# Attention over an adjacency mask on 8 cores: values of two key tiles in one run, a third slot of exponentials, the second mask on GpSimd, Wo loaded later

## The chip, the cores and the metric

One Trainium2 chip, 8 cores. Each core works on its own two of the 16 batches and nothing is exchanged. The time is device microseconds of the slowest of the 8 cores. PE is TensorE, PEld its weight loads, DVE is VectorE, ACT is ScalarE, POOL is GpSimd, and SP is the engine that here only issues DMAs. A name with a q behind it (SPq, ACTq) is an engine's queue of DMA issues.

## The reference, cut to what matters

```python
h = jnp.maximum(_layernorm(x), 0.0)                 # x: (16, 512, 512)
q, k, v = heads(h @ Wq + bq), heads(h @ Wk + bk), heads(h @ Wv + bv)   # 16 heads of 32
scores = einsum('bhqd,bhkd->bhqk', q, k) / sqrt(32)
scores = where(adj[:, None] == 0, -inf, scores)     # adj: (16, 512, 512) int32
out = einsum('bhqk,bhkd->bhqd', softmax(scores), v)
return x + (out.reshape(b, s, 512) @ Wo + bo)
```

## The kernel before

A core has two batches (b) of 512 rows; heads are taken in four groups (g) of four, so there are eight groups u = 4b + g, 0 to 7, which follow each other without a break. Inside a group the 512 keys are four tiles, the slots s = 0 to 3. Accuracy is kept by splitting each operand into a high part and a low part (names with hi and lo).

For each slot TensorE computes the scores of four heads (`score`, L1071 puts the mask into a bank, L1072 adds the product), ScalarE takes the exponential (L683) into `probs[:, s % 2]`, and TensorE multiplies by the values (`values`, L1097). GpSimd adds the exponentials of the four slots (L545, L552) and TensorE reduces these sums over the keys (`sums`, L1106). There are two banks for scores, so score j+2 waits for exponential j. Beside this, TensorE computes for the next group the raw scores whose row maxima VectorE takes (`maximum`, L1041 and L805, through three banks), and one "work item" or more for each slot: "q" and "k" are projections for the group after the next, "v" and "w" values, "h" transposes of the normalised rows, "b" transposes of the mask, "m" the transpose of the 16 maxima, "o" the output product, "d" the sums.

The dependence that sets when a group can begin runs through the queue of SP. In slot 1 the k item is computed; VectorE writes its low part (L815); SP then issues 12 DMAs that build a stack for a later group (L422) and, behind them in the same queue, the two rows of maxima `top_hi` and `top_lo` (L431), which come from the m item of slot 3. The first score of the next group waits for both rows (`rows_in`), and its first maximum for the stack. In what follows "the k low part" is the write of L815 in slot 1, and "the rows" are these two DMAs. For the very first group the rows are issued by ScalarE's queue (L666).

In slot 1 the order on VectorE is: maxima, then `refine` (L837, L841, the reciprocal of the previous group's sums, which waits for ScalarE's L639 and L699, and these for the sums on TensorE), two maxima, then the k low part.

`values` stands, before, once in each slot: after score 3 of slot s > 0 for tile s - 1, and after score 3 of slot 0 for tile 3 of the group before. `steps_of` is the order that all engines share; `MAX_SHARE` says how many maxima a slot has.

## Time and profile before

| | before |
|---|---|
| median of 3 runs | 260.98 us (260.68 to 261.60) |
| profiled execution, time | 262.22 us |
| its span on the slowest core (core 5) | 260.4 us; the eight spans are 252.9 to 260.4 us |
| TensorE busy | 238.8 us (92%) |
| VectorE busy | 168.0 us (65%) |
| ScalarE busy | 149.1 us (57%) |
| GpSimd busy | 138.6 us (53%) |
| granted TensorE clock, core 5 | 9 or more tenths in 38 of 40 slices; 5 in the eighth (45.6 to 52.1 us), 7 in the 37th |

The profile is one execution; its own time is 1.24 us above the median, and 1.8 us of it lie outside the span of the slowest core. A busy share of 92% says how long TensorE had a matmul in it, not that every wait of it is short: the waits at the starts of groups are in the rows below.

### The profile page before, as it was taken

What the parts mean: (1) busy time and instruction counts of PE and PEld (TensorE: products, weight loads), DVE (VectorE), ACT (ScalarE), POOL (GpSimd) and SP (SyncE); (2) the same over time, 40 slices, a digit from 0 to 9 for tenths busy, and PEclk for the clock granted to TensorE, in tenths of its full rate; (3) what the DMA queues carried; (4) which work ended last, traced back from release to release, by engine and by line L of the source; (5) the groups of instructions that cost most, each with busy time, mean ns of one, the idle gap of its engine ahead of it and who ended that gap; (6) DMA issues with size and microseconds to landing.
All of it is one profiled execution on the core that took longest, in us unless ns stands there. A gap on an engine that the chain in (4) does not pass through costs nothing.

```text
span 260.4 us, 3920 instructions; the slowest of 8 cores (252.9 to 260.4 us)
## 1 busy us (share of the span) xinstructions
PE 238.8 (92%) x1227; PEld 144.0 (55%) x1227; DVE 168.0 (65%) x381; ACT 149.1 (57%) x262; POOL 138.6 (53%) x110
## 2 busy tenths in 40 slices
PE   7789996889899989988999999999987999898995
PEld 7678774564356535634556556665634465522563
DVE  2785980367678936779874076807788577677444
ACT  1555026365467646846886778476945475774630
POOL 4347300636944990599276807682698166962100
PEclk9999999599999999999999999999999999997999
DMA  7995898502700465054008200559246101110004
GB/s 153 295 317 155 173 210 192 166 0 65 179 4 0 108 145 158 0 137 110 1 0 193 55 0 0 130 120 240 81 107 142 40 0 43 43 40 0 0 3 161
DMA packets 15132, 25.82 MB, mean 99 GB/s; under 512 B 2428, under 2 KB 2696, under 8 KB 15112
## 3 DMA queue, kind: packets, MB, share of 16 engines
q1 hardware_dynamic: 15024, 25.55, 38.7%
q8 instruction: 10, 0.16, 0.3%
q14 instruction: 10, 0.08, 0.2%
q10 hardware_dynamic: 88, 0.02, 0.0%
HBM read 10.75 MB, written 2.10 MB: 49 GB/s over the span
## 4 chain that ended last, share of the span: by engine, by line
PE 47%; SPq 12%; ACT 11%; DMA 9%; DVE 9%; issue 8%; POOL 2%; ACTq 0%; DVEq 0%; POOLq 0%
PE work L989 14%; SPq L422 9%; PE value L1097 7%; PE score L1072 6%; PE max L1041 6%; DMA prob_sum<-in_L_gnn_Wv_dram 5%; DMA stacks<-top_lo 4%; ACT probs L683 4%; PE score L1071 4%; DVE max L805 3%; PE work L1106 2%; POOL wv_lo L559 2%; PE max L1091 2%; DVE work L837 2%; ACT recip L699 1%
## 5 line engine op out<-in xcount | busy, mean ns | idle before, releaser
L805 DVE CUSTOM_DVE_ANT_0 max<-max,mask_q 128x512 f32<-128x512 f32 x128 | 86.8, 709 | 43.9 <-PE max L1041 43.3
L683 ACT ACTIVATE probs<-score 128x512 f32<-128x512 f32 x123 | 70.4, 597 | 52.0 <-PE score L1072 48.2
L552 POOL TENSOR_TENSOR prob_sum<-prob_sum,probs 128x512 f32<-128x512 f32 x49 | 63.6, 1327 | 9.9 <-ACT probs L683 9.6
L1072 PE MATMUL score<-stacks 98*128 98x512 f32 x123 | 62.3, 523 | 0.6 <-DVE score L870 0.5
L1041 PE MATMUL max<-stacks 96*128 96x512 f32 x128 | 52.9, 427 | 4.5 <-DMA stacks<-attn_hi 2.7
L545 POOL TENSOR_TENSOR prob_sum<-probs 128x512 f32<-128x512 f32 x28 | 35.8, 1299 | 38.2 <-ACT recip L639 27.5
L1041 PEld LDWEIGHTS max<-stacks 96*128 96x128 f32 x128 | 24.5, 193 | 24.3 <-DVE top L805 9.4
L1097 PE MATMUL value<-probs,v_sb 128*32 128x512 f32 x256 | 34.9, 618 | 0.0
L1071 PE MATMUL score<-mask_k,identb 128*128 128x512 bf16 x74 | 29.2, 395 | 4.8 <-DMA stacks<-top_lo 2.9
L1072 PEld LDWEIGHTS score<-stacks 98*128 98x128 f32 x123 | 24.4, 198 | 6.5 <-DVE score L870 2.9
L689 ACT CAST score<-mask_k 128x512 f32<-128x512 bf16 x40 | 23.7, 591 | 1.9
L1071 PEld LDWEIGHTS score<-mask_k,identb 128*128 128x128 bf16 x74 | 7.2, 97 | 27.8 <-issue 13.1
L805 DVE DVE_READ_ACCUMULATOR2_ANT top<- 128x1 f32 x128 | 18.0, 141 | 0.0
L624 ACT ACTIVATE parts<-work,bias_cols 128x512 fp32r<-128x512 f32 x14 | 9.6, 689 | 11.2 <-PE work L989 11.1
L528 POOL TENSOR_TENSOR attn_lo<-attn,attn_hi 128x512 fp32r<-128x512 f32 x4 | 5.3, 1326 | 16.7 <-ACT attn_hi L707 16.7
L559 POOL TENSOR_TENSOR wo_lo<-res,wo_hi 128x2048 fp32r<-128x2048 f32 x1 | 4.5, 4518 | 17.1 <-ACT wo_hi L614 17.1
L1097 PEld LDWEIGHTS value<-probs,v_sb 128*32 128x32 f32 x256 | 5.6, 110 | 12.9 <-issue 11.9
L522 POOL TENSOR_TENSOR attn<-attn,newton 128x512 f32<-128x512 f32 x7 | 10.0, 1430 | 4.4 <-DVE newton L841 4.4
L815 DVE SCALAR_TENSOR_TENSOR parts<-work,bias_cols,parts 128x512 fp32r<-128x512 f32 x14 | 10.4, 746 | 1.8 <-ACT parts L624 1.8
L635 ACT COPY v_sb<-work 128x512 f32<-128x512 f32 x7 | 4.1, 585 | 12.6 <-PE work L989 12.6
L822 DVE SCALAR_TENSOR_TENSOR top_lo<-work,top_hi 16x128 fp32r<-16x128 f32 x7 | 2.0, 279 | 13.6 <-ACT top_hi L632 13.6
L989 PE MATMUL work<-h_hi,wq_hi 128*128 128x512 f32 x28 | 8.2, 415 | 1.8 <-DVE h_lo L819 1.3
(147 smaller groups left out, 372.0 us busy)
## 6 DMA issues: line engine op xcount, KB each, us to landing
stacks<-parts SPq DMA_DIRECT2D x84, 128.0 KB, 2.3
x_sb<-in_x_dram SPq DMA_DIRECT2D x12, 256.0 KB, 4.7
stacks<-attn_hi SPq DMA_DIRECT2D x12, 128.0 KB, 7.3
probs<-in_L_gnn_Wq_dram SPq DMA_DIRECT2D x2, 512.0 KB, 8.0
probs<-in_L_gnn_Wk_dram SPq DMA_DIRECT2D x2, 512.0 KB, 10.4
res<-in_adj_dram SPq DMA_DIRECT2D x4, 256.0 KB, 10.9
prob_sum<-in_L_gnn_Wv_dram SPq DMA_DIRECT2D x1, 1024.0 KB, 13.6
res<-in_L_gnn_Wo_dram SPq DMA_DIRECT2D x1, 1024.0 KB, 11.6
```

The source lines that it names most:

```text
L422: sp.dma_start(stacks[DH * r:DH * (r + 1), slot, :, j, :].bitcast(F32), source[DH * j:DH * (j + 1), pair, :].bitcast(F32)).then_inc(first_ ...
L545: pool.tensor_tensor(prob_sum[:, j, :], probs[:, 0, j, :], probs[:, 1, j, :], ALU.add).then_inc(add_done, 1)
L552: pool.tensor_tensor(prob_sum[:, j, :], prob_sum[:, j, :], probs[:, s % 2, j, :], ALU.add).then_inc(add_done, 1)
L683: act.activation(probs[:, s % 2, j, :], score_bank_of(u, s, j)[:, :], ACT.Exp, scale=SCALE).then_inc(exp_done, 1)
L689: act.copy(score_bank[j % 2][:, :], mask_k[:, s, :]).then_inc(score_seeded, 1)
L805: dve.tensor_tensor_reduce(scores[:, :], scores[:, :], mask_q[:, t, :], 1.0, NEG_MAX, ALU.add, ALU.max, top[:, j * T + t:j * T + t + 1]).t ...
L815: dve.scalar_tensor_tensor(lo[kind], bank_[:, :], bias[kind][:, nth:nth + 1], hi[kind], ALU.add, ALU.subtract).then_inc(split_ready, 1)
L989: mm = pe.matmul(to[:, :], lhs, rhs, start=(n == 0), stop=(n == len(pairs) - 1))
L1041: pe.matmul(max_bank_of(phase, g, n)[:, :], q_stack[0:3 * DH, slot, j, t * P:(t + 1) * P], k_stack[0:3 * DH, slot, j, :], start=True, stop ...
L1071: pe.matmul(to[:, :], identb[:, :], mask_k[:, s, :], start=True, stop=False)
L1072: pe.matmul(to[:, :], k_stack[0:3 * DH + 2, slot, j, s * P:(s + 1) * P], q_stack[0:3 * DH + 2, slot, j, :], start=False, stop=True, skip_g ...
L1097: mm = pe.matmul(value_bank[DH * j:DH * (j + 1), :], v_sb[:, s, h * DH:(h + 1) * DH], probs[:, s % 2, j, :], start=(s == 0), stop=(s == T ...
```

## The change

It does six things.

1. `values` of two key tiles run together in groups 1 to 6: tiles 0 and 1 after score 0 of slot 2, tiles 2 and 3 after score 3 of slot 0 of the next group. Groups 0 and 7 keep the old places (the two tiles of group 6 move to slot 0 of group 7).
2. The exponentials of these groups go round three slots, `probs[:, 0]`, a third one "x", and `probs[:, 1]`. The x slot lies in `res` for batch 0 and in `x_sb` for batch 1, while these are empty.
3. GpSimd instead of VectorE converts the adjacency of batch 1 into the mask (`convert_mask`): two tiles ahead of its last adds of group 2, two at the start of group 3.
4. Wo and bo are loaded behind the first rows of maxima instead of between the first stacks. ScalarE makes `wo_hi` in four pieces in slot 2 of group 0, GpSimd makes `wo_lo` in four pieces at the start of group 1; the first exponential into the x slot (group 1, slot 1) waits for `wo_lo`, since Wo was loaded to `res`.
5. GpSimd instead of VectorE adds the bias to the last residual, which is loaded at the start of group 7 instead of group 5.
6. Small ones: `MAX_SHARE` moves one maximum from slot 1 to slot 2; the row `top_hi` is issued when it is ready, without waiting for `top_lo`; in a slot with an m item ScalarE makes `top_hi` ahead of the seed of the score bank.

```diff
-MAX_SHARE = [5, 7, 4, 0]
+MAX_SHARE = [5, 6, 5, 0]
...
+        def paired(u):
+            return 0 < u < B * G - 1
+        def slot_of(u, s):
+            return "0x1"[(u * T + s - T) % 3] if paired(u) else "01"[s % 2]
+        def exps(u, s, j):
+            slot = slot_of(u, s)
+            if slot == "x":
+                return (res if u < G else x_sb)[:, j, :]
+            return probs[:, int(slot), j, :]
...
             def maxima_rows(slot, count):
-                sp.wait_ge(split_ready, count)
-                for r, src in enumerate((top_hi, top_lo)):
+                for r, (src, ready) in enumerate(((top_hi, hi_ready), (top_lo, split_ready))):
+                    sp.wait_ge(ready, count)
...
+            def load_output_weights():
+                sp.wait_ge(mask_ready, T)
+                sp.dma_start(staged("o"), Wo.rearrange("(c p) n -> p c n", p=P)).then_inc(w_in["o"], DMA)
+                sp.dma_start(bo_all[:, :], bass.AP(tensor=bo.tensor, offset=bo.offset,
+                                                   ap=[[0, P], [1, D]])).then_inc(bo_in, DMA)
...
                                 sp.wait_ge(rows_in, 2 * DMA)
+                            if first:
+                                load_output_weights()
                             load_rows(b + 1)
...
+            def convert_mask(b, tiles):
+                pool.wait_ge(adj_in, b * (T * DMA) + T * DMA)
+                pool.wait_ge(max_done, b * (G * MAXIMA))
+                wait(pool, work_full, work_before(b - 1))
+                for t in tiles:
+                    pool.tensor_scalar(mask_q[:, t, :], adj_sb(b)[:, t, :], 0, MASKED, ALU.is_equal,
+                                       ALU.mult).then_inc(mask_ready, 1)
...
+                    if g == 3 and not last:
+                        convert_mask(b + 1, range(len(CONVERTED_FIRST), T))
+                    if (b, g) == OUTPUT_WEIGHTS_LO_AT:
+                        for c in range(C):
+                            output_weights_lo(c)
                     if g == 3:
                         attention_lo(u - 3, 0)
...
+                        if (g, s) == (2, 3) and not last:
+                            convert_mask(b + 1, CONVERTED_FIRST)
...
+            last_residual_bias(LAST_RESIDUAL_BIAS[0])
             normalise(B * G - 2, G - 2)
             attention_lo(B * G - 2, G - 2)
+            last_residual_bias(LAST_RESIDUAL_BIAS[1])
...
             def exponential(b, g, s, j):
+                held = held_before(u, s)
                 if j == 0:
-                    wait(act, value_done, u * T + (s - 1))
+                    if held is not None:
+                        act.wait_ge(value_done, held[0] * T + held[1] + 1)
+                    elif slot_of(u, s) == "x" and u < G:
+                        act.wait_ge(w_split["o"], C)
...
+                                if (b, g, s) == OUTPUT_WEIGHTS_AT:
+                                    act.wait_ge(w_in["o"], DMA)
+                                    act.copy(w_hi["o"][:, what, :], staged("o")[:, what, :]).then_inc(w_hi_done, 1)
...
-                if last and (g, s) in LAST_RESIDUAL_BIAS:
-                    dve.wait_ge(last_res_in, T * DMA)
-                    for t in LAST_RESIDUAL_BIAS[g, s]:
-                        dve.tensor_tensor(x_sb[:, t, :], x_sb[:, t, :], bo_all[:, :], ALU.add).then_inc(last_res_ready, 1)
-                    if (g, s) == (2, 3):
-                        convert_mask(b + 1)
...
-                                    if s > 0:
+                                    if s > 0 and not paired(u):
                                         values(b, g, s - 1)
-                                    elif u > 0:
-                                        values(b if g > 0 else b - 1, (g - 1) % 4, T - 1)
+                                    if s == 0 and u > 0:
+                                        for done in (T - 2, T - 1) if paired(u - 1) else (T - 1,):
+                                            values(b if g > 0 else b - 1, (g - 1) % 4, done)
+                                if paired(u) and (s, what) == (2, PAIR_AFTER):
+                                    values(b, g, 0)
+                                    values(b, g, 1)
```

On TensorE, the end of slot 0 and the start of slot 1 of group 2, before: `score0` and `score1` are the two score banks, `work1` takes the sums of group 1.

```order
L1072 MATMUL score0<-stacks 128x512
L1041 MATMUL max1<-stacks 128x512
L1072 MATMUL score1<-stacks 128x512
L1097 MATMUL value<-probs,v_sb 32x512 x4
L1106 MATMUL work1<-prob_sum,ones 32x512 x4
L1071 MATMUL score0<-mask_k,identb 128x512
L1072 MATMUL score0<-stacks 128x512
```

The same place in the changed kernel:

```order
L1143 MATMUL score0<-stacks 128x512
L1112 MATMUL max1<-stacks 128x512
L1143 MATMUL score1<-stacks 128x512
L1168 MATMUL value<-probs,v_sb 32x512 x8
L1177 MATMUL work1<-prob_sum,ones 32x512 x4
L1142 MATMUL score0<-mask_k,identb 128x512
L1143 MATMUL score0<-stacks 128x512
```

Ahead of the sums and of all of slot 1 stand the values of two tiles instead of one.

On TensorE, the end of slot 1 and the start of slot 2 of group 2, before:

```order
L1072 MATMUL score0<-stacks 128x512
L1041 MATMUL max0<-stacks 128x512
L1072 MATMUL score1<-stacks 128x512
L1097 MATMUL value<-probs,v_sb 32x512 x4
L1041 MATMUL max1<-stacks 128x512
L1041 MATMUL max2<-stacks 128x512
L1071 MATMUL score0<-mask_k,identb 128x512
L1072 MATMUL score0<-stacks 128x512
```

and in the changed kernel:

```order
L1143 MATMUL score0<-stacks 128x512
L1112 MATMUL max0<-stacks 128x512
L1143 MATMUL score1<-stacks 128x512
L1112 MATMUL max1<-stacks 128x512
L1142 MATMUL score0<-mask_k,identb 128x512
L1143 MATMUL score0<-stacks 128x512
L1168 MATMUL value<-res,v_sb 32x512 x4
L1168 MATMUL value<-probs,v_sb 32x512 x4
```

Between the last score of slot 1 and the first of slot 2, which needs a bank that an exponential empties, the values and one of two maxima are gone; the pair comes behind that score.

On GpSimd, from the last adds of group 0 to the first of group 1, before:

```order
L552 TENSOR_TENSOR prob_sum<-prob_sum,probs 128x512 x6
L516 TENSOR_TENSOR rstd<-var_eps,minus_half 128x4
L552 TENSOR_TENSOR prob_sum<-prob_sum,probs 128x512
L545 TENSOR_TENSOR prob_sum<-probs 128x512 x4
L552 TENSOR_TENSOR prob_sum<-prob_sum,probs 128x512 x7
```

and in the changed kernel:

```order
L592 TENSOR_TENSOR prob_sum<-prob_sum,probs 128x512 x6
L547 TENSOR_TENSOR rstd<-var_eps,minus_half 128x4
L592 TENSOR_TENSOR prob_sum<-prob_sum,probs 128x512
L622 TENSOR_TENSOR wo_lo<-res,wo_hi 128x512 x4
L585 TENSOR_TENSOR prob_sum<-probs,res 128x512 x4
L592 TENSOR_TENSOR prob_sum<-prob_sum,probs 128x512 x7
```

The four subtractions for `wo_lo` stand between the adds of the two groups, where one of the same total size stood ahead of the adds of group 0.

## Rows read from the trace of the kernel before

**Rows 1.** Span and mean granted TensorE clock, two of the eight cores.

```profile
core 4: 259.8 us, clock 0.987
core 5: 260.4 us, clock 0.980
```

**Rows 2.** Timeline of core 5: start us, duration us, engine, line.

```profile
41.64 1.56 ACTq L666 DMA_DIRECT2D stacks<-top_lo  x1
46.28 0.80 PE L1041 MATMUL max<-stacks 96*128 96x512 f32 x1 [2.72 <-DMA stacks<-attn_hi]
47.15 0.61 PE L1071 MATMUL score<-mask_k,identb 128*128 128x512 bf16 x1
```

**Rows 3.** The same places on core 4.

```profile
41.81 1.34 ACTq L666 DMA_DIRECT2D stacks<-top_lo  x1
46.10 0.39 PE L1071 MATMUL score<-mask_k,identb 128*128 128x512 bf16 x1
```

**Rows 4.** DMA issues: count, KB each, median us to landing.

```profile
stacks<-top_lo SPq DMA_DIRECT2D x7, 8.0 KB, 1.8
```

**Rows 5.** Timeline of core 5, TensorE, around values of group 5.

```profile
180.73 1.06 PE L1097 MATMUL value<-probs,v_sb 128*32 128x512 f32 x8
181.61 1.04 PE L1106 MATMUL work<-prob_sum,ones 128*32 128x512 f32 x8
188.03 1.06 PE L1097 MATMUL value<-probs,v_sb 128*32 128x512 f32 x8
189.03 0.88 PE L1041 MATMUL max<-stacks 96*128 96x512 f32 x2
```

**Rows 6.** Timeline of core 5, group 5; last row: end of group 2.

```profile
176.43 0.39 PE L1071 MATMUL score<-mask_k,identb 128*128 128x512 bf16 x1
189.86 0.75 DVE L815 SCALAR_TENSOR_TENSOR parts<-work,bias_cols,parts 128x512 fp32r<-128x512 f32 x1
190.63 8.87 SPq L422 DMA_DIRECT2D stacks<-parts  x12
202.00 0.39 PE L1071 MATMUL score<-mask_k,identb 128*128 128x512 bf16 x1 [1.52 <-DMA stacks<-top_lo]
121.02 0.50 PE L1041 MATMUL max<-stacks 96*128 96x512 f32 x1 [0.36 <-DMA stacks<-parts]
```

**Rows 7.** Timeline of core 5, start of group 1.

```profile
72.94 1.76 POOL L552 TENSOR_TENSOR prob_sum<-prob_sum,probs 128x512 f32<-128x512 f32 x1
79.21 0.60 ACT L683 ACTIVATE probs<-score 128x512 f32<-128x512 f32 x1 [1.54 <-PE score L1072]
```

**Rows 8.** Groups on GpSimd by form: xcount, busy us, mean ns.

```profile
L559 POOL TENSOR_TENSOR wo_lo<-res,wo_hi 128x2048 fp32r<-128x2048 f32 x1 | 4.5, 4518 | 17.1 <-ACT wo_hi L614 17.1
```

**Rows 9.** Timeline of core 5, group 3.

```profile
133.29 1.07 ACT L683 ACTIVATE probs<-score 128x512 f32<-128x512 f32 x2
133.30 1.07 PE L1097 MATMUL value<-probs,v_sb 128*32 128x512 f32 x8
148.35 1.20 PE L989 MATMUL work<-h_hi,wq_hi 128*128 128x512 f32 x4 [0.46 <-ACT mask_k L644]
```

**Rows 10.** VectorE line 795 by form: xcount, busy us, mean ns.

```profile
L795 DVE TENSOR_SCALAR mask_q<-x_sb 128x512 bf16<-128x512 int32 x4 | 5.6, 1466 | 0.0
L795 DVE TENSOR_SCALAR mask_q<-res 128x512 bf16<-128x512 int32 x4 | 1.8, 500 | 0.0
```

**Rows 11.** Timeline of core 5, GpSimd and ScalarE, start of group 3.

```profile
122.59 1.47 POOL L522 TENSOR_TENSOR attn<-attn,newton 128x512 f32<-128x512 f32 x1
126.94 0.73 ACT L704 ACTIVATE attn<-attn,bias_cols 128x512 f32<-128x512 f32 x1
```

**Rows 12.** Timeline of core 5, end of group 6.

```profile
223.03 0.26 ACT L632 ACTIVATE top_hi<-work 16x128 fp32r<-16x128 f32 x1
223.53 3.23 DVE L925 TENSOR_TENSOR x_sb<-x_sb,bo_all 128x512 f32<-128x512 f32 x2
227.73 0.39 PE L1071 MATMUL score<-mask_k,identb 128*128 128x512 bf16 x1 [1.17 <-DMA stacks<-top_lo]
```

More of the change, by code:

```diff
@@ L661, in _ @@
                 if kind == "m":
-                    act.wait_ge(split_ready, splits_before(0))
-                    for r, src in enumerate((top_hi, top_lo)):
+                    for r, (src, ready) in enumerate(((top_hi, hi_ready), (top_lo, split_ready))):
+                        act.wait_ge(ready, splits_before(0))
                         row = 3 * DH + r
@@ L730, in _ @@
                                 exponential(b, g, s, what)
+                                light = what == 0 and any(it[1] == "m" for it in items)
+                                if not light:
+                                    seed(b, g, s, what)
                                 if (b, g, s, what) == (B - 1, G - 1) + LAST_HI:
@@ L898, in _ @@
                 if n == CONVERT_AT:
-                    convert_mask(0)
+                    convert_mask()
                 products = list(PROLOGUE_MAXIMA.get(n, ()))
```

88 lines of the change are left out of this document (54 added, 34 removed).

## The prediction, made before the changed kernel was run

> **What bounds the kernel now.** I read the page first. TensorE is busy for 92% of the span, but the chain that ended last passes from it to ScalarE, VectorE and the queue of SP in every group, so the next view is the timeline around the starts of groups. What the reader is to see there, in group 5: the first score of the group starts at 176.43, VectorE writes the k low part at 189.86 (13.4 later), SP issues its 12 DMAs from 190.63 for 8.87 us, the two rows follow, and the first score of group 6 starts at 202.00, after TensorE has stood idle for 1.52 us for them [rows 6]. Group 2 ends in the same way: TensorE waits at 121.02 for a stack that comes from the same queue [rows 6]. So such a group is not as long as TensorE's work. It is as long as its part up to the k low part, plus the queue. Work of TensorE behind the k low part is free there; work ahead of it is not.
>
> The start shows the same thing. On core 5 ScalarE issues the row `top_lo` at 41.64; TensorE has stood idle for 2.72 us when it starts at 46.28, at half speed (0.80 us for a maximum), and the first score starts at 47.15 [rows 2]. On core 4 the issue stands at 41.81 and the score at 46.10 [rows 3]. A row needs 1.8 us to land where nothing is in its way [rows 4]; here it lands behind Wo.
>
> **The change part by part.**
>
> Wo behind the rows. The issue takes 0.60 us when nothing holds it, and the landing 1.8 [rows 4]: the first score could start at 41.64 + 0.6 + 1.8 = 44.0 on core 5 and at 44.2 on core 4. That is a gain of 3.1 and 1.9 us [rows 2, 3]. Core 5 also loses its idle time and, with it, the low clock that followed. Its mean granted clock is 0.980 over 260.4 us, about 5.2 us lost in all [rows 1]; about two thirds of that, 3.4, stand in the slices from 45.6 on.
>
> The price of it is in group 1. GpSimd finishes the adds of group 0 at 72.94 + 1.76 = 74.70; then come the four pieces of `wo_lo`, which as one took 4.5 [rows 7, 8]. So `wo_lo` is ready at 79.2 at the earliest. The exponential that now waits for it started at 79.21 [rows 7]. One maximum more in slot 2, behind the values, makes the m item, the statistics and so GpSimd's last add some 0.65 later (a VectorE maximum). Four instructions cost a little more than one. I take a wait of 1.1 us, between 0.6 and 1.7. It is on the path: the exponential, the two reciprocals and the k low part follow each other on ScalarE and VectorE, and the queue of SP behind them.
>
> The pairs. A run of values directly ahead of another narrow product costs 0.88 (180.73 to 181.61) and 1.00 ahead of a full-width one (188.03 to 189.03) [rows 5]. Twelve merges in six groups save 12 x 0.12 = 1.4 us of TensorE, a little more with the gap ahead of a run. Against it stands where the runs go. Ahead of the sums of groups 1 to 6 there are now two tiles instead of one, so everything from there to the k low part of the next group comes 0.88 later. Groups 2 and 5, which the queue ends, become 0.88 longer each. What TensorE saves behind the k low part becomes a longer wait for the rows. In group 1 the values ahead are those of group 0, not paired, so it has only the wait for `wo_lo`. Group 4 was close to even between queue and TensorE: I take +0.4, between -0.3 and +0.9.
>
> Group 3 ends on TensorE and ScalarE: the next group's first projection waits 0.46 us for a mask copy of ScalarE at 148.35 [rows 9]. Before score 3 of slot 3 there were the values of three tiles, now there are those of four: 0.88 - 2 x 0.12, some +0.65. The single runs also covered something. At 133.29 two exponentials run for 1.07, and beside them, 133.30 to 134.4, the values [rows 9]; the first score of slot 2 needs the bank which the first of them empties. Without the run TensorE waits there, some 0.3 us, and some 0.4 at the end of slot 2. So slot 3 comes about 1.3 later. The run that is missing behind its last score gives up to 1.1 of that back to TensorE, but the mask copies stand behind the last exponentials on ScalarE and come 1.3 later. I take +1.0, between 0 and 1.3.
>
> Group 6 ends with the rows too: `top_hi` at 223.03, and at 227.73 TensorE has waited 1.17 [rows 12]. Its m item comes 1.3 to 1.6 later by the same count, `top_hi` 0.6 earlier since a seed (0.59) no longer stands ahead of it: I take +0.8, between 0.2 and 1.2.
>
> The bias of the last residual took VectorE 3.23 us at 223.53 [rows 12], ahead of the seeds of group 7. Without it the seeds are early enough to take in most of the 0.88 of the pair of group 6: +0.1, between -0.4 and +0.7. On GpSimd it lies in idle time; if not, `normalise` of group 6 is late next.
>
> The mask on GpSimd. VectorE spent 4 x 1.466 = 5.9 us on it while GpSimd was busy, and 0.500 each alone [rows 10]. It gains nothing on the path: the k low part comes 13.4 us after the group's start in group 5 [rows 6], where there is no conversion, and no later in group 3. On GpSimd the four stand ahead of `normalise` of group 1, which ended at 122.59 + 1.47 = 124.1, while ScalarE took its result at 126.94 [rows 11]. With the 0.88 by which ScalarE comes later there is room for 3.8 us, 0.9 each, some more where ScalarE then had slack. I bound a conversion from below by 0.5 [rows 10] and from above by the 1.13 per 512 columns of a subtraction with two inputs [rows 8], and take 0.9, since it has one input; nothing is added for it, 0.5 us at the upper bound. The Trainium skill ("GPSIMD Engine Reference", section "4.1 Engine selection") calls one-input elementwise work on GpSimd roughly as fast as on VectorE and two-input work about twice as slow. By it a conversion would be near the 0.5 of [rows 10] and the sum the same; no row here shows it on GpSimd.
>
> The wo_hi pieces (four of about 0.5 in slot 2 of group 0) and the lighter waits of the third slot are costed at nothing: ScalarE has idle time there, and group 0 ends on the queue as well.
>
> The sum: 1.1 + 0.9 + 1.0 + 0.4 + 0.9 + 0.8 + 0.1 = 5.2 us more from the first score to the end. Core 4: 259.8 - 1.9 + 5.2 = 263.1. Core 5: 260.4 - 3.1 - 3.4 + 5.2 = 259.1 [rows 1]. The slowest of eight should be near core 4: 262.7 of span. The profiled execution lies 1.8 above its span and 1.24 above the median of the runs: 262.7 + 1.8 - 1.2 = 263.3; I say 263.2 us, 0.9% slower.
>
> **The rivals.**
>
> TensorE's own work sets the pace after all. For it: 92% busy, and idle times at the group starts of 1.5 us at most once the first is past. Against it: these idle times stand exactly behind the queue [rows 6]. It decides if the k low part does not come later by the 0.88, that is if it stays 13.4 us behind the first score. Then the merges give 1.4 to 2.6, the start 1.9 to 3.1, and the low clock of core 5 a part of its 3.4: about 256.5 us, faster.
>
> The clock. After the 2.72 us of idle time the clock of core 5 was at its lower level, 1.2 instead of 2.4 GHz [rows 2]. The wait at the start of group 2 would grow to about 3 us and that of group 6 from 1.52 to 2.6. If they bring the same, each costs 1.7 to 3.4 us on the cores that it meets, and the slowest core meets most: 266 us. After 1.52 us the scores ran at full speed [rows 6], so I leave it out of the sum. The Trainium skill ("TensorE: Matmul & The Clock Gate", "Part 1: The HAM clock gate (the "warmup" mystery)") says that the throttled state is the default and that activity releases it; by that rule longer waits are the danger of this change, and the trace at 46.28 agrees.
>
> The change cancels itself: half of my costs (2.6) against the gain of the start (1.9 to 3.1), no change, about 261.
>
> **How the numbers follow.** Slower by the path: 0.50; slower with the clock: 0.10; no change: 0.15; faster: 0.25. The low ends of my terms give 0.6 + 0.9 + 0 - 0.3 + 0.9 + 0.2 - 0.4 = 1.9 and so 259.9, the high ends 7.7 and 265.7; with the rivals the range is 257.2 to 266.5. The measurement tells about 0.3%, 0.8 us, from no change: faster 0.25, same 0.15, slower 0.60.
>
> **What the profile would show.** The first score of group 0 at about 44 on all cores. In group 1 an exponential of slot 1 that waits for `wo_lo`, about 1 us. The k low part of groups 2 to 5 at 14.2 to 14.3 us behind the group's first score instead of 13.4. Longer waits of TensorE for the rows at the starts of groups 2, 3, 6 and 7. GpSimd's four conversions at 0.5 to 1.1 us. I am wrong if the distance to the k low part stays 13.4, if the queue of SP is no longer what releases the groups, or if the conversions take 2 us and hold ScalarE (then +4 in group 3).

## The result, and the profile after

| | median (runs) | against the kernel before |
|---|---|---|
| before | 261.03 us (260.68 to 261.60, 4 runs) | |
| after | 267.44 us (266.03 to 268.11, 4 runs) | 1.0236, 95% interval 1.0190 to 1.0282 |

The forecast was 263.2 us, with a range of 257.2 to 266.5. The direction was right, and the time lies outside the range. In some executions the cores of a die run at a lower granted clock; such slow executions are left out of every ratio here, and not of the medians. The profiled execution took 266.03 us. Its spans:

```profile
core 2: 264.2 us, clock 0.981
core 4: 263.2 us, clock 0.986
core 5: 264.1 us, clock 0.981
```

Core 4 had been forecast at 263.1 and core 5 at 259.1 [rows 1]. That core 4 meets the forecast is chance, as the table below shows. The page of the changed kernel says first who lost and who gained work. These are its lines of busy time, with the granted clock in 40 slices behind them:

```profile
PE 235.0 (89%) x1227; PEld 145.4 (55%) x1227; DVE 160.3 (61%) x373; ACT 148.2 (56%) x265; POOL 151.1 (57%) x121
PEclk9999999999999999997979999999999799999999
PE 55%; ACT 10%; POOL 9%; DMA 7%; issue 7%; SPq 6%; DVE 4%; ACTq 0%; POOLq 0%; DVEq 0%
```

TensorE is busy for 3.8 us less than before (238.8, on core 5, at the same mean clock), VectorE 7.7 less, GpSimd 12.5 more, and the kernel is longer. GpSimd now holds 9% of the chain that ended last (2% before). The low clock of the start is gone, and there are three slices at 7 tenths: two in group 3 and one in group 6.

The view that decides is the length of each group. I read it from the timeline of all eight cores: from the first score of a group (the first matmul `score<-mask_k` behind the issue of `top_lo`) to the first score of the next, and for group 7 to the last matmul. The means over the cores, in us; with means the terms add up to the end:

| | first score | g0 | g1 | g2 | g3 | g4 | g5 | g6 | g7 | end |
|---|---|---|---|---|---|---|---|---|---|---|
| before | 46.2 | 23.7 | 25.9 | 24.4 | 27.9 | 26.8 | 25.3 | 25.6 | 28.6 | 254.3 |
| after | 44.1 | 23.1 | 25.2 | 25.3 | 34.8 | 26.7 | 26.6 | 25.8 | 28.6 | 260.2 |
| forecast of the difference | -1.9 to -3.1 | 0 | +1.1 | +0.9 | +1.0 | +0.4 | +0.9 | +0.8 | +0.1 | |
| measured difference | -2.1 | -0.6 | -0.8 | +0.9 | +6.9 | -0.1 | +1.3 | +0.3 | 0.0 | +5.9 |

One number stands out: group 3, by 6 us more than forecast. Here is its first half on core 2, engine by engine (start us, duration us, engine, line; in brackets the idle time before and what ended it). GpSimd first:

```profile
113.27 3.94 POOL L568 TENSOR_SCALAR mask_q<-x_sb 128x512 bf16<-128x512 int32 x2
117.29 4.18 POOL L592 TENSOR_TENSOR prob_sum<-prob_sum,res 128x512 f32<-128x512 f32 x3
121.55 3.92 POOL L568 TENSOR_SCALAR mask_q<-x_sb 128x512 bf16<-128x512 int32 x2
125.56 1.28 POOL L559 TENSOR_TENSOR attn_lo<-attn,attn_hi 128x512 fp32r<-128x512 f32 x1
126.79 1.28 POOL L553 TENSOR_TENSOR attn<-attn,newton 128x512 f32<-128x512 f32 x1
```

Then ScalarE, TensorE and VectorE of the same core:

```profile
128.11 0.72 ACT L774 ACTIVATE attn<-attn,bias_cols 128x512 f32<-128x512 f32 x1 [3.63 <-POOL attn L553]
116.81 0.50 PE L1112 MATMUL max<-stacks 96*128 96x512 f32 x1 [1.75 <-DMA stacks<-parts]
117.57 0.39 PE L1142 MATMUL score<-mask_k,identb 128*128 128x512 bf16 x1 [0.26 <-DMA stacks<-top_lo]
119.39 1.91 PE L1060 MATMUL work<-h_lo,wq_hi 128*128 128x512 f32 x4
123.41 1.07 PE L1168 MATMUL value<-probs,v_sb 128*32 128x512 f32 x8
124.29 1.04 PE L1168 MATMUL value<-res,v_sb 128*32 128x512 f32 x8
128.69 1.09 PE L1060 MATMUL work<-h_lo,wk_hi 128*128 128x512 f32 x4
132.87 0.47 PE L1143 MATMUL score<-stacks 98*128 98x512 f32 x1 [1.42 <-ACT score L759]
134.80 0.40 PE L1088 MATMUL work<-identb,mask_q 128*128 128x128 bf16 x4 [1.24 <-DVE newton L918]
135.57 3.58 PE L1168 MATMUL value<-probs,v_sb 128*32 128x512 f32 x16
117.49 0.70 DVE L882 CUSTOM_DVE_ANT_0 max<-max,mask_q 128x512 f32<-128x512 f32 x1 [4.55 <-PE max L1112]
135.91 0.74 DVE L892 SCALAR_TENSOR_TENSOR parts<-work,bias_cols,parts 128x512 fp32r<-128x512 f32 x1
```

Read the rows of GpSimd and ScalarE from top to bottom. Four conversions take 3.94 + 3.92 us where 3.6 had been forecast, so `normalise` ends at 128.07, 10.5 us behind the first score at 117.57, where on core 5 before it ended at 124.06, 2.4 behind it [rows 11]. ScalarE stands idle for 3.63 us for it, with the exponentials and the score banks' seeds queued behind. TensorE therefore waits 1.42 us for a seeded bank and 1.24 for the reciprocals. The k low part comes at 135.91, 18.3 us behind that score; in [rows 6] it was 13.4, and the forecast was 14.2 to 14.3. And the 16 `value` matmuls at 135.57 take 3.58 us where the 16 from 123.41 took 1.92: TensorE is at the lower of its two clock levels. It had been there once before in this group: the product at 119.39 takes 1.91 us where the like one at 128.69 takes 1.09. That first fall of the clock stands behind the wait of 1.75 us for a stack at 116.81, and ahead of every wait that the conversions caused. Cores 0 to 5 show one fall at each of the two places; on cores 6 and 7 the clock is low in one stretch of double length from 133.6 and 134.0. The windows view of group 3 on core 5 gives the two halves of the loss. Its columns are length, then busy time with count for PE, PEld, DVE, ACT and POOL, then granted clock, DMA share, GB/s. Changed kernel:

```profile
117.36:152.07 34.71, 30.72 (x145) 18.55 (x146) 15.47 (x38) 20.50 (x38) 26.55 (x20) 0.90 0.20 47
```

and the kernel before:

```profile
121.71:149.63 27.92, 27.35 (x146) 16.83 (x147) 15.80 (x39) 20.82 (x38) 18.75 (x15) 1.00 0.25 59
```

TensorE's busy time grew by 3.4 us with the same work: that is the clock (at 0.90 of the clock, some 3.4 of the 34.71 us are lost). Its idle time grew from 0.6 to 4.0: that is the wait.

Two more places, which answer to [rows 6, 7]. On core 5, GpSimd's `wo_lo` and the wait of the first exponential into the x slot:

```profile
68.96 5.19 POOL L622 TENSOR_TENSOR wo_lo<-res,wo_hi 128x512 fp32r<-128x512 f32 x4
74.19 0.60 ACT L750 ACTIVATE res<-score 128x512 f32<-128x512 f32 x1 [2.61 <-POOL wo_lo L622]
```

On core 2, TensorE at the start of group 6:

```profile
205.78 0.39 PE L1142 MATMUL score<-mask_k,identb 128*128 128x512 bf16 x1 [3.15 <-DMA stacks<-top_lo]
207.22 0.99 PE L1143 MATMUL score<-stacks 98*128 98x512 f32 x1
```

The exponential waits for `wo_lo` as forecast. At the start of group 6 TensorE stands idle for 3.15 us instead of 1.3 on this core, and 1.4 us later a score takes 0.99 where the one at full speed takes 0.58: the rival of the clock, at one of the places named for it.

### The profile page after: what moved, and what is told of

Its sections match the earlier page's. It is cut to its first block, busy times and chain, and to the rows that moved or that the text cites. A ratio compares the mean times of both kernels' runs of the same rounds, so it can differ in the third digit from the quotient of the medians.

```text
span 264.2 us, 3926 instructions; the slowest of 8 cores (262.5 to 264.2 us)
## 1 busy us (share of the span) xinstructions
PE 235.0 (89%) x1227; PEld 145.4 (55%) x1227; DVE 160.3 (61%) x373; ACT 148.2 (56%) x265; POOL 151.1 (57%) x121
## 4 chain that ended last, share of the span: by engine, by line
PE 55%; ACT 10%; POOL 9%; DMA 7%; issue 7%; SPq 6%; DVE 4%; ACTq 0%; POOLq 0%; DVEq 0%
PE work L1060 17%; PE value L1168 10%; PE max L1112 7%; PE score L1143 7%; DMA prob_sum<-in_L_gnn_Wv_dram 5%; PE score L1142 5%; ACT probs L750 3%; POOL prob_sum L592 3%; SPq L447 3%; POOL mask_q L568 2%; PE work L1177 2%; DMA stacks<-top_lo 2%; POOL wv_lo L599 2%; PE max L1162 2%; DVE max L882 1%
## 5 line engine op out<-in xcount | busy, mean ns | idle before, releaser
L882 DVE CUSTOM_DVE_ANT_0 max<-max,mask_q 128x512 f32<-128x512 f32 x128 | 87.9, 704 | 57.0 <-PE max L1112 55.8
L750 ACT ACTIVATE probs<-score 128x512 f32<-128x512 f32 x91 | 52.3, 597 | 37.8 <-PE score L1143 37.2
L1112 PE MATMUL max<-stacks 96*128 96x512 f32 x128 | 50.7, 411 | 1.8 <-DMA stacks<-parts 1.7
L592 POOL TENSOR_TENSOR prob_sum<-prob_sum,probs 128x512 f32<-128x512 f32 x35 | 44.4, 1289 | 5.5 <-ACT probs L750 5.4
L585 POOL TENSOR_TENSOR prob_sum<-probs 128x512 f32<-128x512 f32 x12 | 15.1, 1283 | 36.0 <-ACT probs L750 24.4
L1112 PEld LDWEIGHTS max<-stacks 96*128 96x128 f32 x128 | 24.5, 193 | 15.3 <-issue 5.0
L1168 PE MATMUL value<-probs,v_sb 128*32 128x512 f32 x192 | 26.8, 648 | 0.0
L759 ACT CAST score<-mask_k 128x512 f32<-128x512 bf16 x40 | 23.6, 589 | 1.7
L750 ACT ACTIVATE x_sb<-score 128x512 f32<-128x512 f32 x16 | 9.1, 594 | 8.0 <-PE score L1143 8.0
L750 ACT ACTIVATE res<-score 128x512 f32<-128x512 f32 x16 | 9.1, 596 | 7.5 <-PE score L1143 7.5
L592 POOL TENSOR_TENSOR prob_sum<-prob_sum,res 128x512 f32<-128x512 f32 x7 | 9.3, 1342 | 5.4 <-ACT res L750 5.3
L1168 PEld LDWEIGHTS value<-probs,v_sb 128*32 128x32 f32 x192 | 5.2, 114 | 12.5 <-issue 10.1
L892 DVE SCALAR_TENSOR_TENSOR parts<-work,bias_cols,parts 128x512 fp32r<-128x512 f32 x14 | 10.5, 746 | 1.8 <-ACT parts L685 1.8
L592 POOL TENSOR_TENSOR prob_sum<-prob_sum,x_sb 128x512 f32<-128x512 f32 x7 | 9.8, 1410 | 2.8 <-ACT x_sb L750 2.8
```

Of the source, the lines that this page charges most:

```text
L585: pool.tensor_tensor(prob_sum[:, j, :], exps(u, 0, j), exps(u, 1, j), ALU.add).then_inc(add_done, 1)
L592: pool.tensor_tensor(prob_sum[:, j, :], prob_sum[:, j, :], exps(u, s, j), ALU.add).then_inc(add_done, 1)
L750: act.activation(exps(u, s, j), score_bank_of(u, s, j)[:, :], ACT.Exp, scale=SCALE).then_inc(exp_done, 1)
L759: act.copy(score_bank[j % 2][:, :], mask_k[:, s, :]).then_inc(score_seeded, 1)
L882: dve.tensor_tensor_reduce(scores[:, :], scores[:, :], mask_q[:, t, :], 1.0, NEG_MAX, ALU.add, ALU.max, top[:, j * T + t:j * T + t + 1]).t ...
L892: dve.scalar_tensor_tensor(lo[kind], bank_[:, :], bias[kind][:, nth:nth + 1], hi[kind], ALU.add, ALU.subtract).then_inc(split_ready, 1)
```

## The experiments

Twelve kernels were run, in three sets: e1 to e4, e5 to e8, e9 to e12, each set on a chip of its own. Times are medians; the ratio, with its 95% interval, is against the kernel before, timed beside the set (medians 262.48, 261.83 and 262.04 us), so the ratios are what to compare. The group lengths are means over the cores of one profiled execution, as above. "A fall of the clock" is a stretch in which the granted clock is at the lower of its two levels.

| | first | g0 | g1 | g2 | g3 | g4 | g5 | g6 | g7 | end |
|---|---|---|---|---|---|---|---|---|---|---|
| e1 mask on VectorE | 44.5 | 23.1 | 25.3 | 25.3 | 29.8 | 26.7 | 26.4 | 25.6 | 29.0 | 255.7 |
| e2 before + mask on GpSimd | 46.3 | 23.6 | 25.7 | 24.4 | 34.2 | 26.8 | 25.7 | 25.8 | 28.2 | 260.6 |
| e3 normalise first | 44.9 | 22.3 | 26.0 | 25.3 | 29.7 | 26.7 | 26.8 | 26.8 | 28.6 | 257.0 |
| e4 single values | 44.9 | 23.0 | 25.3 | 24.4 | 33.8 | 26.0 | 25.7 | 23.9 | 28.6 | 255.6 |
| e5 single, mask on VectorE | 44.2 | 22.6 | 25.4 | 24.4 | 28.7 | 26.0 | 25.2 | 24.1 | 28.4 | 249.1 |
| e6 single, normalise first | 44.1 | 22.4 | 25.6 | 24.4 | 27.8 | 26.0 | 25.7 | 24.3 | 28.2 | 248.5 |
| e7 before + Wo late | 44.1 | 22.3 | 25.5 | 24.4 | 27.9 | 26.8 | 25.5 | 25.8 | 28.4 | 250.8 |
| e9 first pair only | 44.3 | 22.9 | 26.1 | 24.4 | 28.3 | 27.1 | 24.5 | 24.4 | 27.8 | 249.8 |
| e10 second pair only | 44.2 | 22.8 | 25.0 | 25.3 | 29.7 | 26.4 | 26.2 | 25.4 | 28.6 | 253.5 |
| e11 old MAX_SHARE | 44.0 | 23.0 | 25.7 | 24.4 | 28.0 | 26.8 | 25.4 | 24.7 | 27.8 | 249.8 |
| e12 bias on VectorE | 44.5 | 22.5 | 25.5 | 24.4 | 28.6 | 26.0 | 25.7 | 24.3 | 28.4 | 250.0 |

### e1: the second mask on VectorE again

```diff
-                    if g == 3 and not last:
-                        convert_mask(b + 1, range(len(CONVERTED_FIRST), T))     # GpSimd
...
-                        if (g, s) == (2, 3) and not last:
-                            convert_mask(b + 1, CONVERTED_FIRST)                # GpSimd
...
+                    if (g, s) == (2, 3):
+                        convert_mask(b + 1)                                     # VectorE, aside()
```

> The changed kernel with one part undone: VectorE converts the second mask again, after slot 3 of group 2, as before. Theory 1 (GpSimd's conversions of 1.9 to 2.0 us each stand ahead of the normalise of group 1, hold ScalarE for 3.6 us and TensorE behind it, and the low clock in group 3 follows from these waits): group 3, from its first score to that of group 4, goes from 34.7 us back to 28 to 29.5, the low clock in group 3 is gone, and the time is about 261 us. Theory 2 (the pairs and the third slot hold group 3, the conversions only stand beside): group 3 stays above 33 and the time above 265. Theory 3 (both are needed): as theory 1 here, and told apart by the two runs that do one part alone.

264.01 us, ratio 1.0066 (1.0033 to 1.0099). Group 3 fell from 34.8 to 29.8: theory 2 is out. But the time is not the 261 that was expected, the kernel is still slower than before, and the low clock is not gone everywhere: group 3 has two lengths. TensorE on core 1 and on core 5 (busy time, granted clock, DMA share, GB/s):

```profile
117.65:146.49 28.84, 27.12 (x145) 1.00 0.24 57
...
117.05:147.46 30.41, 28.69 (x146) 0.94 0.23 54
```

The 1.57 us between them are TensorE's busy time, so that is the price of one fall of the clock. It comes on five of the eight cores, at the start of the group, behind the waits of TensorE for the stack and the rows (in the changed kernel 1.75 us at 116.81 on core 2, where it was 0.44 before). The other three cores waited as long (the stack's wait is 1.58 to 1.75 us on all eight) and show no fall. So something other than the conversions costs time too, and e4 takes the pairs out.

### e2: the kernel before with GpSimd's conversions alone

The maxima of the next batch wait for the mask tile by tile here, as in the changed kernel.

```diff
+                    if g == 3 and not last:
+                        convert_mask(b + 1, (2, 3))       # GpSimd, start of group 3
...
+                        if (g, s) == (2, 3) and not last:
+                            convert_mask(b + 1, (0, 1))   # GpSimd, ahead of its last adds of group 2
...
-                    if (g, s) == (2, 3):
-                        convert_mask(b + 1)               # VectorE
```

> The kernel before with one part alone: GpSimd converts the second mask, two tiles ahead of its adds of slot 3 of group 2 and two at the start of group 3, as in the changed kernel. Theory 1: a conversion takes 1.9 to 2.0 us, ScalarE waits about 3 us for GpSimd's normalise early in group 3, and the kernel before becomes 4 to 6 us longer (265 to 267). Theory 2: within 1 us of 261. Theory 3 (the conversions cost only together with the pairs): between, less than 2.5 us.

269.72 us, ratio 1.0272 (1.0202 to 1.0342). Alone they cost 7 us, more than the 4 to 6 that theory 1 gave, and more than in company (5 us of group 3, after against e1): theory 3 is out. Group 3 is 34.2 and all others stay within 0.4. ScalarE and GpSimd on core 2:

```profile
126.26 3.92 POOL L537 TENSOR_SCALAR mask_q<-x_sb 128x512 bf16<-128x512 int32 x2
132.84 0.72 ACT L717 ACTIVATE attn<-attn,bias_cols 128x512 f32<-128x512 f32 x1 [4.92 <-POOL attn L522]
```

ScalarE is held 4.92 us, longer than the 3.63 of the changed kernel. On core 3 group 3 is 33.5 us at a clock of 0.90, on core 4 it is 35.5 at 0.86.

### e3: normalise ahead of the last two conversions

```diff
                     if g == 3:
                         attention_lo(u - 3, 0)
                     if not (first and g < 2):
                         normalise(u - 2, (g - 2) % 4)
                         if g != 2:
                             attention_lo(u - 2, (g - 2) % 4)
+                    if g == 3 and not last:
+                        convert_mask(b + 1, range(len(CONVERTED_FIRST), T))
```

(the same call stood ahead of these lines)

> The changed kernel, one order on GpSimd changed: at the start of group 3 the normalise of group 1 and both low parts of attention come ahead of the two conversions, not behind them. The conversions still take 7.7 us in all. Theory 1, in its narrow form (what costs is that normalise holds ScalarE): group 3 falls from 34.7 to 30 or less, ScalarE's wait of 3.6 us is gone, and the time is 261 to 263 us. If the length of the conversions is what costs, wherever they stand (the adds of group 3 and so the sums come later), it stays above 264. Theory 2: no change, 266 to 267.

264.63 us, ratio 1.0075 (1.0041 to 1.0108): as good as e1, with the four conversions still on GpSimd at full length. Core 2:

```profile
124.32 1.29 POOL L553 TENSOR_TENSOR attn<-attn,newton 128x512 f32<-128x512 f32 x1
125.65 0.72 ACT L774 ACTIVATE attn<-attn,bias_cols 128x512 f32<-128x512 f32 x1 [1.08 <-POOL attn L553]
128.48 3.92 POOL L568 TENSOR_SCALAR mask_q<-x_sb 128x512 bf16<-128x512 int32 x2
```

The expectation was 261 to 263; that part missed, since it left out what the pairs cost (and in this profile the clock fell around the start of group 6 on seven of the eight cores). Group 3 at 29.7 is what was asked: the price of the conversions is the order in GpSimd's queue, not their length.

### e4: values one tile at a time

```diff
         def paired(u):
-            return 0 < u < B * G - 1
+            return False
```

> The changed kernel without the pairs and the third slot: values after each slot and two slots of exponentials, as before; all other parts stay, GpSimd's conversions too. Theory 1: group 3 stays at 33 to 35 us; groups 2 and 5 give back the 0.9 and 1.4 us by which they had grown; the time is 263.5 to 265.5. Theory 2: group 3 falls to 28 or 29 and the time is about 260. Theory 3: group 3 falls by more than half of its 6.7.

262.20 us, ratio 1.0019 (0.9987 to 1.0050), lower than the 263.5 to 265.5 of theory 1. Group 3 stays at 33.8, so the pairs don't make it long. But group 2 gives back 0.9, group 4 0.7, group 5 0.9 and group 6 1.9: the pairs cost over 4 us.

### e5: both undone

The edit is that of e1 and that of e4.

> The changed kernel with both costly parts undone: values after each slot (no pairs, no third slot) and the second mask converted on VectorE; the late Wo, the bias on GpSimd and the small parts stay. Additive theory: group 3 goes from 33.7 us in the run with single values to 27.9 or a little less, all other groups stay as in that run, the low clock of group 3 is gone, and the time is 256 to 257 us, 1.5 to 2% under the kernel before. Rival: VectorE, with four conversions more, or the queue of SP is late instead and takes half of it back; then group 3 stays above 30, or group 4 or 5 grows by over 1 us, and the time is 259 or more.

257.04 us, ratio 0.9809 (0.9762 to 0.9855). Group 3 is 28.7, not 27.9; the other groups stayed within 0.5 of e4, and no core has a fall of the clock in group 3. The additive theory holds to within 1 us: with e5 as the ground, the conversions cost 2.1% (e4) and the pairs 2.6% (e1), and both together 4.3%. These ratios come from three sets, each taken against the kernel before in its own set.

### e6: single values, normalise first

The edit is that of e3 and that of e4.

> As the run before it in this set (single values), but the four conversions stay on GpSimd and normalise stands ahead of the last two. If the holding of ScalarE was their whole price, group 3 is 27.9 to 28.5 us and the time within 0.5 us of the run with the conversions on VectorE. If the 7.7 us on GpSimd still cost something through later adds, group 3 is 29 to 31.

256.75 us, ratio 0.9791 (0.9748 to 0.9834). Group 3 is 27.8, and the time is that of e5. So where nothing waits behind them, 7.7 us of conversions on GpSimd cost nothing that the intervals would show. It also says what the pairs cost in group 3: on the cores of e3 without a fall of the clock it is 29.0 to 29.2, here 27.8.

### e7: the kernel before with the late Wo alone

> The kernel before with one part alone: Wo and bo behind the first rows, wo_hi in four pieces in slot 2 of group 0, wo_lo in four pieces at the start of group 1. Theory: the first score of group 0 comes at 43.5 to 44.5 us instead of 46.4 (median of the cores), group 1 stays near 25.6 since no exponential waits for wo_lo here, group 6 stays at 25.6, and the time is 258 to 259.5 us. Rival: wo_lo ahead of the adds makes group 1 longer by over 1 us and the gain is under 1 us. What the bias on GpSimd and the small parts are worth is then what is left: about 2 to 3 us.

258.23 us, ratio 0.9853 (0.9816 to 0.9890): part 4 of the change, without any other, is worth 1.5%. Of the 3.5 us of the end, 2.1 stand ahead of the first score, 1.4 in group 0 and 0.4 in group 1, less 0.3 in the other groups.

### e8: four forms on GpSimd

```diff
-                for t in tiles:
-                    pool.tensor_scalar(mask_q[:, t, :], adj_sb(b)[:, t, :], 0, MASKED, ALU.is_equal, ALU.mult)
+                    # t == 0
+                        pool.tensor_scalar(mask_q[:, t, :], x_sb[:, t, :], 0, MASKED, ALU.is_equal, ALU.mult)
+                    # t == 1
+                        pool.tensor_scalar(mask_q[:, t, :], adj_sb(b)[:, t, :], 0, None, ALU.is_equal)
+                    # t == 2
+                        pool.tensor_scalar(mask_q[:, t, :], x_sb[:, t, :], MASKED, None, ALU.mult)
+                    # t == 3
+                        pool.tensor_copy(mask_q[:, t, :], adj_sb(b)[:, t, :])
```

> The kernel of the second run of this set with four forms in place of GpSimd's four conversions, one for each key tile, all 128 by 512 into bfloat16: tile 0 as before but with the input read as float32 (is_equal, then mult), tile 1 from int32 with is_equal alone, tile 2 from float32 with mult alone, tile 3 a plain copy from int32. The mask of batch 1 is therefore not the mask; only the durations of these four and what follows on GpSimd are read. If the second operation is what costs, tile 1 takes about half of 1.93 us; if the int32 input does, tile 0 and 2 take about 1 us or less and tile 1 and 3 about 1.9; if GpSimd takes its 1.9 whatever the form, all four are alike.

The kernel is that of e6, which the expectation calls the second of the set, and its second mask is not the mask, so its results are not those of the reference; the float32 input is the same memory read as another type. One execution, no ratio. GpSimd by form (count, busy us, mean ns):

```profile
L569 POOL TENSOR_SCALAR mask_q<-x_sb 128x512 bf16<-128x512 f32 x1 | 1.9, 1942 | 0.1
L572 POOL TENSOR_SCALAR mask_q<-x_sb 128x512 bf16<-128x512 int32 x1 | 1.5, 1497 | 0.1
L575 POOL TENSOR_SCALAR mask_q<-x_sb 128x512 bf16<-128x512 f32 x1 | 1.5, 1496 | 0.1
L578 POOL CAST mask_q<-x_sb 128x512 bf16<-128x512 int32 x1 | 0.6, 612 | 0.1
```

None of the three guesses holds as it stands. The type of the input does nothing (1.94 and 1.93, 1.50 and 1.50). The second operation adds 0.43, the first costs 1.50, and a plain conversion 0.61. What is dear is the form with a scalar operation.

### e9 and e10: one pair each, the mask on VectorE

```diff
 # e9: tiles 0 and 1 together in slot 2, tile 2 after slot 3, tile 3 in the next slot 0
-                                    if s > 0 and not paired(u):
+                                    if s > 0 and (not paired(u) or s == 3):
...
-                                        for done in (T - 2, T - 1) if paired(u - 1) else (T - 1,):
+                                        for done in (T - 1,):
 # e10: tiles 0 and 1 after slots 1 and 2, tiles 2 and 3 together in the next slot 0
-                                    if s > 0 and not paired(u):
+                                    if s > 0 and (not paired(u) or s < 3):
...
-                                if paired(u) and (s, what) == (2, PAIR_AFTER):
-                                    values(b, g, 0)
-                                    values(b, g, 1)
```

> The changed kernel with the second mask on VectorE and only one of the two pairs of a group: tiles 0 and 1 together after score 0 of slot 2; tile 2 runs after slot 3, tile 3 alone in slot 0 of the next group, as before. The third slot stays. Theory of place (a pair costs where it stands ahead of the k low part): the k low part falls from 14.3 back to 13.4 us behind the first score in groups 2, 4 and 5, group 2 is 24.4 us and group 5 25.3 to 25.8, group 6 near 24 to 24.5, and the time is 258 to 260 us, against 264.0 with both pairs and 257.0 with none. Rival (it is the third slot and its waits, not the place of the values): the groups stay at 25.3, 26.6 and the time at 262 or more.

> As the run before, with the other pair only: tiles 0 and 1 run one by one after slots 1 and 2, tiles 2 and 3 together in slot 0 of the next group, ahead of the sums. Theory of place: the k low part stays at 14.3 us, group 2 at 25.3, group 4 at 26.7, group 5 at 26.5, some cores fall to the low clock behind the longer wait at the start of group 6, and the time is 261.5 to 264 us. Rival: as group 2 here 24.4 and the time near that of the run with the first pair only.

e9: 257.56 us, ratio 0.9816 (0.9761 to 0.9870). e10: 260.88 us, ratio 0.9985 (0.9950 to 1.0021). Core 3, group 2, first score and k low part, of e9:

```profile
93.68 0.39 PE L1142 MATMUL score<-mask_k,identb 128*128 128x512 bf16 x1
107.10 0.74 DVE L890 SCALAR_TENSOR_TENSOR parts<-work,bias_cols,parts 128x512 fp32r<-128x512 f32 x1
```

and of e10:

```profile
92.01 0.39 PE L1142 MATMUL score<-mask_k,identb 128*128 128x512 bf16 x1
106.30 0.75 DVE L890 SCALAR_TENSOR_TENSOR parts<-work,bias_cols,parts 128x512 fp32r<-128x512 f32 x1
107.07 7.62 SPq L447 DMA_DIRECT2D stacks<-parts  x12
114.73 0.58 SPq L456 DMA_DIRECT2D stacks<-top_hi  x1
```

13.4 us with the first pair, 14.3 with the second. The first pair, behind the k low part, costs no more than the runs differ by (group 1 is 0.7 and group 4 1.0 longer than in e5, group 5 0.6 shorter; what lengthens group 4 stays open). The second, ahead of the sums, costs 1.8%, though the time is below the 261.5 that had been expected at least. The third slot, which e9 keeps, costs nothing that shows. Both pairs cost more than the two alone add up to: 1.0066 in e1 against 0.9985 here, 0.8% that no experiment places; e1 comes from another set.

### e11 and e12: small parts undone in e5

```diff
 # e11
-MAX_SHARE = [5, 6, 5, 0]
-MAX_FIRST = [0, 5, 11, 16]
+MAX_SHARE = [5, 7, 4, 0]
+MAX_FIRST = [0, 5, 12, 16]
 # e12: load_residual(b) at (1, 0); in VectorE's aside(), no longer on GpSimd
+                if last and (g, s) in {(2, 3): (0, 1), (3, 3): (2, 3)}:
+                        dve.tensor_tensor(x_sb[:, t, :], x_sb[:, t, :], bo_all[:, :], ALU.add).then_inc(last_res_ready, 1)
```

> The kernel of 257.0 us (single values, mask on VectorE) with one small part undone: MAX_SHARE [5, 7, 4, 0] as before. What I want to place is where 0.75 us of group 4 (26.78 to 26.04) and 1.6 us of group 6 (25.6 to 23.9) come from. If from the maximum moved to slot 2, group 4 goes back to 26.8 and group 6 to 25 or more, and the time is 258.5 to 259.5 us; if from the bias on GpSimd, the seed behind top_hi or the row issued early, these groups stay and the time is within 0.5 us of 257.0.

> The same kernel of 257.0 us with another part undone: VectorE adds the bias to the last residual, two tiles after slot 3 of group 6 and two after slot 3 of group 7, and it is loaded in group 5, as before. If the bias is what made group 6 shorter, group 6 goes from 23.9 back to 25 to 25.6 us and group 7 by 0.3 to 0.5 longer, and the time is 258.5 to 259.5; if the seed behind top_hi and the row issued early did it, group 6 stays at 23.9 and the time rises by 0.5 us at most.

e11: 259.78 us, ratio 0.9887 (0.9841 to 0.9933). e12: 256.71 us, ratio 0.9798 (0.9747 to 0.9850). The maximum in slot 2 is what shortened group 4 (26.8 to 26.0), and it lengthened group 3 by 0.7 where VectorE has the mask; by the ends of the two profiles it is worth 0.7 us, by the ratios 0.8%, with intervals that overlap: a small gain, its size open. The bias on GpSimd is worth nothing. Of group 6, about 1 us of its gain is left for the early `top_hi`; that was not tried by itself.

## Why the prediction was wrong

**The step that failed** is the mask on GpSimd: "I bound a conversion from below by 0.5 [rows 10] and from above by the 1.13 per 512 columns of a subtraction with two inputs [rows 8], and take 0.9, since it has one input; nothing is added for it, 0.5 us at the upper bound." It takes 1.93, twice the 0.9. The upper bound came from a row of another operation on the same engine, and e8 shows that with one input GpSimd takes from 0.61 to 1.94 by the operation, on either side of the 1.13. At 1.93 the four need 7.9 us where the text had worked out room for 3.8; the 4.1 that are over are near the 3.63 us for which ScalarE stood idle. The arithmetic of the slack was right, and its one price was wrong. I had put the case among the things that would make me wrong, "+4 in group 3", and neither gave it a chance nor let it into the range, although the slack was used up from 0.95 us a conversion on. Against e1 the conversions cost 5.0 in group 3: about 2.3 of it are idle time of TensorE (4.0 against the 1.7 of e1), and 2.4 the clock (3.4 on every core against 1.6 on five of eight). The Trainium skill ("GPSIMD Engine Reference", section "4.1 Engine selection") says of elementwise work on GpSimd that "1-input is roughly line-rate", and puts two-input work at about twice VectorE's time. For this operation the trace disagrees, and the measurement decides: 1.93 against 0.50 on VectorE alone [rows 10], with 1.50 and 0.61 for simpler forms. Contention with VectorE is no excuse for it: the first two conversions of core 2 ran from 113.27 to 117.21 while VectorE was idle, in the 4.55 us ahead of 117.49.

**The second half of the miss is the clock.** It was a rival with a chance of 0.10, at 266 us, placed at the starts of groups 2 and 6. One fall costs 1.6 us (e1). It fell at the start of group 6 on cores 1, 2, 3 and 5 (26.5 to 26.8 us against 24.9 to 25.2 on the others), as that rival says, and not in group 2. In group 3 every core lost twice that, 3.4 us. Half of it, on cores 0 to 5, stands behind the wait at the start of the group, which the pairs and not the conversions made longer (about 1.9 us in all on average, 1.9 in e1 and 0.7 in e5); the rest stands behind the waits that the conversions caused. Yet e4, without the pairs, loses the same 3.4 in group 3 (clock 0.90 on every core), so the two causes don't add up there. "After 1.52 us the scores ran at full speed [rows 6], so I leave it out of the sum" was a true row and a poor reason: the change made the waits at the start of group 6 2.5 to 3.2 us long, and the trace of the kernel before shows a fall on another core. There the waits at the starts of groups reach 1.98 and 2.10 us (cores 4 and 6), not the "1.5 us at most" of the prediction. On core 4:

```profile
201.25 0.39 PE L1071 MATMUL score<-mask_k,identb 128*128 128x512 bf16 x1 [1.98 <-DMA stacks<-top_lo]
201.29 0.59 PE L1072 MATMUL score<-stacks 98*128 98x512 f32 x1
202.88 0.99 PE L1072 MATMUL score<-stacks 98*128 98x512 f32 x1
```

A score takes 0.99 us 1.6 us behind that wait, and group 6 takes 27.4 us there against 24.5 to 25.9 on the other cores. Core 6 waited 2.10 us and its clock did not fall, so a wait of this length makes a fall possible and not certain. The Trainium skill ("TensorE: Matmul & The Clock Gate", "Part 1: The HAM clock gate (the "warmup" mystery)") has the throttled state as the default that activity releases. The trace agrees in direction, with 0.90 of the clock in a group with 4.0 us of idle time and 1.00 in one with 0.6.

**Wo behind the rows** came out as said: the first score at 44.1 on average, where 44.0 and 44.2 had been worked out. The whole part is worth 3.5 to 3.8 us (e7), somewhat more than the 1.9 to 3.1 of the start, since group 0 gains 1.4 too (0.6 in the changed kernel).

**The wait for wo_lo** is there: ScalarE waits 2.61 us for it on core 5, and 1.54 for the score in [rows 7], so 1.1 more, as forecast; on core 2 it waits 1.52, and the score ends that wait. Group 1 is 26.0 on cores 1 and 5 and 24.9 on the others, where the group's first score had itself come up to 1.2 late. But it hardly lengthens the kernel. Groups 0 and 1 together take 48.3 us in the changed kernel, and 48.0 to 48.3 in e4, e5 and e6, which have no such wait. So the 1.1 of the sum was paid on ScalarE and came out as 0.3 at most on the path. Against before, group 1 is even shorter: it took 25.9 then, with a fall of the clock on cores 2 and 4.

**The pairs.** The k low part stands 14.3 us behind the first score in groups 2 and 5 and 14.4 in group 4, forecast 14.2 to 14.3. Group 2 became 0.9 longer (forecast 0.88). Of the longer waits of TensorE forecast at the starts of groups 2, 3, 6 and 7, those of 3 and 6 came (1.9 and 2.8 us on average, 0.6 and 1.3 before, counted over the last 1.5 us ahead of the first score and any wait that reaches into them); those of 2 and 7 did not (0.7 each, 0.9 and 0.8 before). In groups 2 to 7 the pairs cost 5.9 us (e1 less e5), where my terms sum to 4.1; the excess is in groups 5 to 7, 3.3 for 1.8. Falls of the clock around the start of group 6, on two cores of e1, are a part of it, and in group 7 the cores without a fall take 28.6 us with the pairs and 27.8 without, 0.8 where I had put 0.1. In group 3 the +1.0 can't be read from e1: of the 1.1 between e1 and e5, 1.0 is the clock on five cores, and without a fall both take 28.8, since there the moved maximum and the mask on VectorE had lengthened the group already (28.0 in e11). With the mask on GpSimd, e3 against e6, the pairs cost 1.2 to 1.4 at full clock, near the forecast. For group 4, +0.4 was forecast, -0.1 measured: the pair took 0.7 and the moved maximum gave 0.7 (e4, e11), which I had costed only as a delay in group 1.

**Group 6 and 7.** Forecast +0.8 and +0.1, measured +0.3 and 0.0. Without the pair, group 6 is 23.9 against 25.6 (e4): the early `top_hi` and the moved maximum were worth more than I had given them, and the pair and the clock took it back. The relief of VectorE by the bias, which I made a reason for group 7, is nothing (e12).

So the errors had two signs. Without GpSimd's conversions ahead of `normalise` the change measures 1.0066 or 1.0075 (e1, e3), 262.8 to 263.0 us, near my 263.2; in part that is luck, since the 1.1 for `wo_lo` was too much and the falls of the clock, which e1 and e3 have too, were not in the sum. The high ends of the terms add up to 7.6 and not 7.7, and the 0.5 us that a conversion at its upper bound would cost is not among them; with both put right the high ends come to 266.1, still below the measured time.

**A version that beats both** is e6 or e5: the change without the pairs and with `normalise` ahead of the conversions, or with these on VectorE. They take 0.979 and 0.981 of the time before.

## What to carry to other kernels

When work moves to another engine, its price has to come from a row of the same operation on that engine; where there is none, take the slack first, work out the price at which it is used up, and give the case beyond it a chance of its own. On an engine that works in order, put the result that another engine waits for ahead of the long work that nobody waits for yet: one order of two calls was worth 1.6% here. A merge of two short runs saves some 0.12 us (an estimate from [rows 5]), and it costs a whole run, 0.88, where it pulls one ahead of the chain that sets the end of a stage; ask on which side of that chain a merge puts its work. And before a rival of the clock is left out because one core shows no fall, look at the same place on all the cores.

## What the runs showed of the hardware

On GpSimd, 128 by 512 elements into bfloat16 took 0.61 us as a plain conversion, 1.50 with one scalar operation and 1.93 to 1.94 with two, from int32 and float32 alike (e8), while most adds, subtractions and products of two float32 tiles took 1.27 to 1.30 in the changed kernel (the dearest group of them 1.42 on average). VectorE takes 0.50 for the form that takes GpSimd 1.93, and 1.47 on average in a stretch in which GpSimd was busy [rows 10]. I had expected the form with two input tiles to be the dearest, and only the plain conversion is cheaper.

In groups 3 and 6 the granted clock of TensorE fell behind waits of 1.2 to 3.2 us, single or close together. One fall cost 1.6 us, and at the same place, with about the same wait, it came on some cores and not on others (e1, group 3: five of eight).
